# Identity products in TensorE's waits, and GpSimd's clearings shared with ScalarE, in a four-block deformable network

**Profile.** How to read it: one execution, slowest core, us unless ns; L and a number is a source line. 1 busy time by engine, 2 the same in 40 slices (tenths; PEclk the granted TensorE clock), 3 DMA queues, 4 the chain that set the end, 5 groups by cost and what they waited for, 6 DMA issues and landing times.

```text
span 519.2 us, 11541 instructions
## 1 busy us (share of the span) xinstructions
PE 443.9 (85%) x3371; PEld 398.4 (77%) x3371; DVE 435.6 (84%) x719; ACT 407.2 (78%) x546; POOL 281.7 (54%) x191
## 2 busy tenths in 40 slices
PE   1695899999999999999995288999992469999994
PEld 0692799999999999999995046999990116899993
DVE  4798588999889889999896975798999877589897
ACT  5586899999999999999995587877866178887871
POOL 6144566666666665666668300588880000187884
PEclk9997899999999999999998599999995769999997
DMA  5500000000000000000000000000000000000001
GB/s 139 123 3 1 1 2 1 0 0 0 0 0 0 0 0 0 0 0 0 0 0 1 0 0 1 2 0 0 0 1 0 0 2 1 1 1 0 1 0 41
DMA packets 3504, 4.17 MB, mean 8 GB/s; under 512 B 1769, under 2 KB 2732, under 8 KB 3482
## 3 DMA queue, kind: packets, MB, share of 16 engines
q1 hardware_dynamic: 2956, 3.41, 2.4%
q10 hardware_dynamic: 528, 0.52, 0.3%
HBM read 2.36 MB, written 0.52 MB: 6 GB/s over the span
## 4 chain that ended last, share of the span: by engine, by line
PE 77%; DVE 11%; ACT 5%; issue 4%; POOL 1%; DMA 1%; DVEq 0%; ACTq 0%; POOLq 0%
PE PB L1215 29%; PE PB L1321 23%; PE PB L1199 6%; PE PB L1303 5%; PE PB L1230 4%; PE PB L1287 3%; DVE XR L763 3%; PE PB L1222 3%; PE PB L1385 1%; ACT RELMSK L679 1%; PE PB L1168 1%; DVE BST L740 1%; DVE ROWD L968 1%; DMA X<-in_x 1%; DVE HAT L896 1%
## 5 line engine op out<-in xcount | busy, mean ns | idle before, releaser
L1215 PE MATMUL PB<-ARENA,HAT 128*128 x1152 | 181.6, 300 | 0.3 <-issue 0.3
L1215 PEld LDWEIGHTS PB<-ARENA,HAT 128*128 128x128 f32 x1152 | 161.6, 190 | 3.1 <-issue 0.9
L816 DVE TENSOR_TENSOR PROD<-PB,ROWH 128x480 f32<-128x480 f32 x192 | 117.8, 653 | 22.9 <-PE PB L1215 19.8
L1321 PEld LDWEIGHTS PB<-ARENA,HAT 128*128 128x128 f32 x1152 | 128.8, 192 | 3.3 <-issue 3.3
L1321 PE MATMUL PB<-ARENA,HAT 128*128 x1152 | 129.1, 275 | 2.4 <-ACT ARENA L669 2.4
L662 ACT ACTIVATE HAT<-ROWH,PCONST 32x1152 f32<-32x1152 f32 x72 | 90.2, 1253 | 11.0 <-PE PB L1321 10.1
L522 ACT ACTIVATE HAT<-PB 128x512 f32<-128x512 f32 x153 | 85.5, 598 | 12.2 <-PE PB L1199 11.7
L397 POOL TENSOR_TENSOR PROD<-PROD 128x720 f32<-128x720 f32 x32 | 53.8, 1682 | 59.3 <-DVE PROD L816 59.3
L530 ACT ACTIVATE HAT<-HAT,PCONST 128x1024 f32<-128x1024 f32 x66 | 82.9, 1257 | 0.5
L828 DVE TENSOR_REDUCE VAL<-PROD 128x144 f32<-128x1440 f32 x64 | 78.8, 1273 | 4.8 <-DVE PROD L816 1.5
L1199 PE MATMUL PB<-ARENA,SELB 110*128 (+1 forms) x306 | 60.2, 280 | 5.1 <-ACT HAT L522 2.9
(11 more groups left out here) (153 smaller groups left out, 598.6 us busy)
## 6 DMA issues: line engine op xcount, KB each, us to landing
X<-in_x SPq DMA_DIRECT2D x1, 512.0 KB, 3.9
ARENA<-PROD SPq DMA_DIRECT2D x4, 128.0 KB, 2.8
out<-RES SPq DMA_DIRECT2D x1, 512.0 KB, 2.6
ROWD<-in_selb SPq DMA_DIRECT2D x1, 495.0 KB
TOGEN<-in_togen SPq DMA_DIRECT2D x1, 288.0 KB
WR<-in_wr SPq DMA_DIRECT2D x2, 144.0 KB, 2.3
ARENA<-RES ACTq DMA_DIRECT2D x2, 128.0 KB, 3.2
ARENA<-RES SPq DMA_DIRECT2D x2, 128.0 KB, 3.6
```

The lines of the kernel that those rows point to most:

```text
L816: ins = nc.vector.tensor_tensor(prod.rearrange("p (m r w) -> p m r w", m=nb, w=w), z.rearrange("p (m r w) -> p m r w", m=nb, w=w), rowh.un ...
L1215: ins = nc.tensor.matmul(o, lhs, rhs, start=True, stop=True)
L1321: ins = nc.tensor.matmul(Z_BANK[j * 2 + k][:, (t - a) * R_COLS:(t - a + 1) * R_COLS].rearrange("p (y o) -> p y o", y=R_WIN), HATR[:, parit ...
```

**Timings so far.**

- time, median of 3: 521.16 us
- the profiled execution: its own time: 521.03 us
- its span: 519.2 us
- mean granted TensorE clock: 0.942
- PE / DVE / ACT / POOL busy: 443.9 / 435.6 / 407.2 / 281.7 us
- chain that ended last, by engine: PE 77%, DVE 11%, ACT 5%, issue 4%
- L1287 (the three convolutions): 23.5 us busy, 32.2 us idle before, released by DVE XR L763
- granted clock, 48 to 56 us: 0.50
- granted clock, 64 to 260 us: 1.00
- granted clock, 290 to 298 us: 0.50
- granted clock, 300 to 384 us: 1.00
- granted clock, 412 to 424 us: 0.50
- the middle convolution (399.23 us): 7.88 us

**Computes.**

```python
def reference(x, ...):                       # x: 4 x 32 x 32 x 32, float32
    x = x + L0(gn(x), ...)                   # attention, 1x1 maps, deformable sampling of feat_up in 8 groups, relu
    x = x + L1(gn(x), ...)                   # 3x3 conv -> offsets and mask; deformable conv
    x = x + L2(gn(x), ...)                   # 3x3 conv on tiles whose largest value is over 1e-6
    x = x + L3(gn(x), ...)                   # 3x3 conv -> offsets; deformable conv
    return x
# gn: each channel of each image is brought to mean 0 and variance 1
# deformable: bilinear samples at (y + ky + dy, x + kx + dx), zero outside, times the weights
```

**Patch.**

`keep_warm(count, bank, n)` is new: TensorE multiplies the identity matrix with 4 x n columns of itself, `count` times, into a bank that nobody reads then. It is called before block 0, in the first distances of block 0, around the last transposes and contraction of block 0, after its output transposes, and in each convolution once the group statistics are there (5 or 3 times) and again between the two halves (2 times). GpSimd clears XNB first, then only the first half of HAT; ScalarE clears the second half in three pieces by a copy with scale 0. GpSimd's clearing of YR moves from the end of block 0 to the start of the kernel, behind that of YACC.

```diff
--- before.py
+++ after.py
@@ -233,6 +233,7 @@
         gn_var = sem("gn_var")
         gn_std = sem("gn_std")
         gn_done = sem("gn_done")
+        half_zero = sem("half_zero")
         map_biased, yr_zero, sum_zero = sem("map_biased"), sem("yr_zero"), sem("sum_zero")
         gn_scale, copy_dve, copy_act = sem("gn_scale"), sem("copy_dve"), sem("copy_act")
         ft0_zero = sem("ft0_zero")
@@ -354,6 +355,8 @@
                                     ALU.add).then_inc(up_ready, 1)
             nc.gpsimd.memset(XPARTS[:, :, B * HW:PXPAD], 0.0).then_inc(xp_pad, 1)
             nc.gpsimd.memset(YACC[:, :], 0.0).then_inc(S0["y_zero"], 1)
+            pool.wait_ge(scaled_ready, 1)
+            nc.gpsimd.memset(YR[:, :], 0.0).then_inc(yr_zero, 1)
             nc.gpsimd.memset(XR[:, :, 0:H + 2:H + 1, :], 0.0).then_inc(border_zero, 1)
             nc.gpsimd.memset(XR[:, :, 1:H + 1, 0:W:W - 1], 0.0).then_inc(border_zero, 1)
 
@@ -469,11 +472,10 @@
 
             row_hats()
 
-            nc.gpsimd.memset(HAT[:, 1:], 0.0).then_inc(hat_zero, 1)
             nc.gpsimd.memset(XNB, 0.0).then_inc(xnb_zero, 1)
+            nc.gpsimd.memset(HAT[:, 1:FILL_COLS], 0.0).then_inc(hat_zero, 1)
             nc.gpsimd.memset(FC[:, 0:R_PAD, :, :], 0.0)
             nc.gpsimd.memset(FC[:, R_PAD + H:R_ROWS, :, :], 0.0).then_inc(fc_zero, 1)
-            nc.gpsimd.memset(YR[:, :], 0.0).then_inc(yr_zero, 1)
             pool.wait_ge(ld_w1, 192)
             row_sums(S1)
             row_sums(S3)
@@ -585,7 +587,14 @@
                             values(event0 + step * STEP + 1)
                             absolute(1 - u, nfill, used, (7, 8))
                             column_hat(1 - u, nfill, GROUPS[3])
-                    values(event0 + TILES)
+
+                    act.wait_ge(S0["z_ready"], done0 + (TILES * 6 + SEED))
+                    third = FILL_COLS // 3
+                    for k in range(3):
+                        part = HAT[:, FILL_COLS + k * third:FILL_COLS + (k + 1) * third]
+                        nc.scalar.activation(part, part, ACT.Copy, scale=0.0).then_inc(half_zero, 1)
+                        if k == 1:
+                            values(event0 + TILES)
 
 
             act.wait_ge(ld_fs, 16)
@@ -683,6 +692,7 @@
                 act.wait_ge(s["px_turned"], SEED + 1)
                 absolute()
                 act.wait_ge(hat_zero, 2)
+                act.wait_ge(half_zero, 3)
                 act.wait_ge(s["abs_done"], SEED + 1)
                 weighted_row(1)
                 block(0, 0)
@@ -1157,6 +1167,12 @@
 
         @block.tensor
         def _(pe):
+            def keep_warm(count, bank, n=PT):
+
+                for _ in range(count):
+                    nc.tensor.matmul(bank[:, 0:4 * n].rearrange("p (r m) -> p r m", r=4), IDENT[:, :],
+                                     IDENT[:, 0:n].unsqueeze(1).to_broadcast([P, 4, n]), start=True, stop=True)
+
             def columns():
 
                 s = S0
@@ -1189,6 +1205,8 @@
                 def distances(parity, fill, px0, chunks, fresh=False):
 
                     for k in chunks:
+                        if fresh and k >= 2:
+                            keep_warm(1, T_BANK, 32)
                         c, m = CHUNKS[k]
                         m0 = fill * nchunk + k
                         if not (fresh and k < 2):
@@ -1264,7 +1282,10 @@
                                         if k == K - 1:
                                             transposes(event, val00 + tile * 2, 1 - t)
                                     contract(event, t)
+                    pe.wait_ge(s["abs_done"], SEED + (fill0 + STEPS + 1) * nchunk)
+                    keep_warm(3, D_BANK[0])
                     transposes(event0 + TILES, val00 + TILES * 2, 1)
+                    keep_warm(1, D_BANK[0], 64)
                     contract(event0 + TILES, 0)
 
                 pe.wait_ge(s["y_done"], y_end)
@@ -1276,10 +1297,15 @@
                         ins = nc.tensor.transpose(D_BANK[j][:, k * PT:(k + 1) * PT],
                                                   YACC[:, first * C:(first + B) * C], IDENT[:, :])
                     ins.then_inc(s["res_mm"], 1)
+                keep_warm(3, T_BANK)
 
             def conv(n, done):
 
+                pe.wait_ge(gn_var, n + 2)
+                keep_warm(5 if n == 0 else 3, T_BANK)
                 for j in range(2):
+                    if j == 1:
+                        keep_warm(2, T_BANK)
                     pe.wait_ge(copy_dve, 2 * n + j + 1)
                     pe.wait_ge(copy_act, 2 * n + j + 1)
                     for ky in range(K):
@@ -1397,6 +1424,7 @@
             flag(s, Z_BANK[0])
             feat_arm(1)
             flag_everywhere(s, Z_BANK[0])
+            keep_warm(1, Z_BANK[3])
             pe.wait_ge(xt_act, 4)
             pe.wait_ge(xt_dve, 4)
             pe.wait_ge(xp_pad, 1)
```

**Outcome.** New time over old: 0.9879, so faster.

The changed kernel takes 514.93 us (median of 4 runs, 514.03 to 516.67) against 521.16: a ratio of 0.9879, 95% interval 0.985 to 0.9909. The span of the profiled execution went from 519.2 to 513.1 us, the mean granted clock from 0.942 to 0.977.

A forecast was written before the change was run, and what follows sets the result against it. Bound by VectorE's shifted copies, then the convolution, then ScalarE's evacuations, TensorE only at low clock. Terms -2.5 -0.8 -1.2 -2.1 -0.7 -0.5 +1.0 = -6.8 gave 514.4 us, 8 in 10 between 511.0 and 517.5.

The forecast's parts named there:

- VectorE's first shifted copy: End of block 0: GpSimd's clearings seem to hold this 3.1 us copy; ending them near 285.7 saves 2.5 us.
- Kept from half clock: First convolution: its first half ran at half clock, 4.6 us against about 2.7; fillers keep the clock up, saving 1.2 us.
- ScalarE's pieces fit its idle time: End of block 0: three clearing pieces, about 1.6 us each, fit ScalarE's idle time before and after its last value copy.
- Last transposes of block 0: End of block 0: TensorE kept busy saves about 0.8 us in the last contraction and transposes.
- Last convolution: Last convolution: clock rises about when data come, the second half then waits for VectorE; 2.1 of 2.7 us kept.
- the identity products end with the wait for VectorE's copies: Last convolution: fillers start at 413.2 in the wait, clock should rise about when the data come; part of the 2.1 us.
- Middle convolution: Middle convolution: the second half's wait for VectorE leaves a saving of 0.7 us.
- Start of the kernel: Start of block 0 gives 0.5 us; the moved clearing comes into GpSimd work the VectorE cast sits out, costing 1.0 us.
- The way to a slower kernel: Three convolutions: clock stays low, two 3.4 us fillers delay second halves, about 5.7 us each, about 538 us; slower 0.06.

**Why the prediction was right, and where it missed.**

The prediction was 514.4 us, from seven terms that sum to -6.8 us; measured was 514.93 us, 6.2 less than before, and the spans differ by 6.1. That the total is this close is in part luck: the last transposes, the middle and the last convolution gave 1.4 us less than forecast, and the start of the kernel, forecast at a loss of 0.5 us, came out even.

- **The main cause: VectorE's first shifted copy no longer sits out GpSimd's clearings, and TensorE's clock is up when the data come.** Together they shorten the stage from L1's statistics to the end of its convolution from 17.41 to 13.55 us, 3.9 of the 6.1 us. The first copy went from 3.08 to 0.47 us, 2.6 us as forecast (2.5). Kept from half clock, the convolution and what hangs on it gave 1.25 us (forecast 1.2), although the two identity products between its halves held its second half up by 0.38 us, which the forecast did not name. That the clearings held the copy is shown by bringing them back: with GpSimd's half of HAT cleared twice, so that GpSimd ended at 289.3 us instead of 285.7, the first copy took 1.76 us, this stage 15.27, and the kernel 517.92.
- **The parts do not add up.** With the changes to the clearings alone the kernel gained 1.1 us, with the identity products alone 2.1, with both 6.2. With the clearings alone the first copy took 0.47 us, but the first half of the convolution ran at half clock, in 5.38 us. With the products alone the copy still took 3.5 us, TensorE stood idle for 3.7 us behind its fillers (the identity products), the clock fell, and the first half took 4.48 us instead of 2.78. The sum wasn't harmed, since it counted the fillers with the copy already unblocked, but it treated the terms as if each were worth its number by itself.
- **That ScalarE's pieces fit its idle time** held: its last value copy began at 280.25 us against 280.20, and the pieces took 1.4 to 1.5 us each, where the forecast had about 1.6.
- **Last transposes of block 0, forecast 0.8 us:** 0.4. The four transposes on the chain went from 1.13 to 0.67 us; the contraction kept its 0.87 us.
- **Last convolution, forecast 2.1 us:** 1.6. The step that failed is that the identity products end with the wait for VectorE's copies. The three before the first half, begun at half clock, took 5.49 us and ended 0.3 us after its copies; the two between the halves ended 0.6 us after the copies of the second.
- **Middle convolution, forecast 0.7 us:** 0.25. I took the copies of the second half as what comes next; VectorE's two maxima (1.22 and 1.14 us) stand behind them, and now set that stage.
- **Start of the kernel, forecast +1.0 for the cast and -0.5 for the clock:** net zero by the first contraction (61.80 us against 61.78). The cast did grow by 0.90 us. What I missed is that the longer cast also lengthens TensorE's pause to 2.44 us, and in the profiled execution the clock was low behind it (0.58), so that the 32 transposes took 5.16 us instead of 4.0. With the YR clearing put back behind the others the pause was 0.48 us and the kernel took 512.93 us, 2.0 less than the changed one; with the clearing left at the start and two more identity products, which leave a pause of 0.69 us, it took 514.10 us. So moving that clearing to the start cost about 2 us and bought nothing: put back, it ended at 284.7 us, 0.5 before VectorE's first copy, which stayed short.
- **The way to a slower kernel, the clock staying low in spite of the fillers,** did not come: all six halves ran in 2.7 to 2.8 us. The page "TensorE: Matmul & The Clock Gate" of the Trainium skill, Part 1, states that half rate is the default and that activity raises it; the trace agrees, as the first weight loads of the first fillers came 0.85 us apart, and 0.43 us later on.
- **The fillers between the halves** are worth nothing that was measured on the median: without them 515.25 us against 514.93. But the profiled execution without them shows the clock down in all three second halves (3.8 and 4.5 us), which cost it 3.1 us, and it was the slowest of its five, at 520.03 us. Another 2.0 us of it went in block 0, which has nothing to do with them.

What stays open: which executions lose the clock in a pause of 1.5 to 2.5 us. At the start of the kernel the changed kernel lost it behind a pause of 2.44 us, and two others with the same code up to there kept it behind 2.49 and 1.67 us; before the first convolution one kernel kept it behind 2.32 us; between the halves of a convolution a pause of 1.58 us lost it. So the length of the pause alone does not decide. L1's statistics began between 284.4 and 289.1 us over the kernels tried, and part of that is this clock, not their code.

**What to carry to other kernels.**

An engine that is off the critical path can still hold the critical one. Where an elementwise instruction is several times longer than its equals and ends when GpSimd's clearings end, move or shorten the clearings, and look at what the new place delays. When TensorE's clock is kept up with filler work, the last filler has to end just before the data come: too early and the clock can fall, too late and the filler is on the chain; and everything that moves the data's arrival, such as a blocked copy, decides whether the fillers pay at all.

**What the runs showed of the hardware.**

- A VectorE copy of 32 x 527 elements took 0.47 us with no GpSimd clearing beside it. It took 3.08 us where it began inside a GpSimd clearing that had 0.9 us to go, behind which three more followed at once, and 3.54 us with the same string in the kernel with the identity products alone. The Trainium skill, "SBUF — State Buffer", section "Who interferes with whom", states that GpSimd and some VectorE modes exclude each other for the length of one instruction. In those two traces the copy sat out four clearings; with HAT cleared twice it got through when the first one ended. At the start of the kernel with the YR clearing put back, a cast got in ahead of the last clearing of the string too, after 2.81 us instead of 3.28. The measurement decides: the wait can last for a string of them, and need not.
- The granted clock of the windows reads 1.00 from 10 to 14 us in the kernel after, while the first fillers ran at half rate (loads 0.85 us apart). Before the first change of the clock the column can't be trusted; the spacing of equal instructions can.
- Behind a pause of 1.58 us the clock was down for the work that followed (4.48 us for a half that takes 2.78); behind pauses of 2.32 and 2.49 us in another execution it was not (2.78 us for such a half, 4.0 us for the 32 transposes).
